# A decoder layer on eight cores: attention scores in column tiles of 32, whole-array turned outputs, sixteen probability slots, plain float32 keys

### What is the reference?

```python
# linear attention
q = softmax(x @ Wq, over each head's 64 dims) * SCALE;  k = softmax(x @ Wk, over tokens);  v = x @ Wv
context = einsum('bhdn,bhen->bhde', k, v);  out = einsum('bhde,bhdn->bhen', context, q)
x = layernorm(x + out @ Wo + bo)
# cross-attention, HEADS 16, HEAD_DIM 16
scores = einsum('bhnd,bhmd->bhnm', Q, K) * SCALE
attn = softmax(scores, axis=-1)
x = layernorm(x + einsum('bhnm,bhmd->bhnd', attn, V) @ Wo + bo)
# feed-forward, rank 64, d_ff 1024
x = layernorm(x + (gelu((x @ U1) @ V1 + b1) @ U2) @ V2 + b2)
```

### Which lines change?

The scores for maxima and for exps, and the turned maxima, are issued by `by_columns`: one product with 128 columns of weights becomes four with 32, each at its own column tile (the turned maxima take only the 8 or 16 columns in use). The turned outputs stay transposes of the whole array. The probabilities get sixteen slots, eight of them in an array that stage 1 leaves free. The keys are a plain float32 product of the raw inputs, so that their high and low splits and eight warm-up products go; the attention output's combined weights get their own array. The residual of the last chunk is put into `y` before the wait for the turned outputs, the last feed-forward product is written in two halves, and the order of the steps and of the loads is another on every engine (the lists are left out here but for their beginning).

```diff
+SLOTS = 16
+COLUMNS = 32
 STAGE1 = steps("""
-    ka 0, ka 1, ka 2, ka 3, k 0, k 1, k 2, k 3, V 0, ek 0, ek 1, V 1, q 0, ek 2, q 1, ek 3, q 2, V 2, V 3, q 3, ctx, qT 0,
+    ka 0, ka 1, ka 2, ka 3, k 0, k 1, k 2, k 3, V 0, V 1, q 0, ek 0, ek 1, ek 2, q 1, V 2, ek 3, V 3, q 2, q 3, ctx, qT 0,
...
 SP_ORDER = steps("""
-    load_wv, load_wvc, load_wq, load_v1, load_x, load_wkc, ones, load_c, load_woc, load_wo, load_wqc, kX 1, qX 0, qlo 0,
+    load_wv, ones, load_wqc, load_wq, load_c, load_wkc, load_v1, load_wo, load_wvc, load_x, kX 1, qX 0, qlo 0, qX 1,
...
-        wk_a, wq_a, wv_a = (sb(n, [P, 2, C, HID], F32R) for n in ("wk_a", "wq_a", "wv_a"))
+        G = sb("G", [P, 2, J, D], F32R)
+        wq_a, wv_a = (sb(n, [P, 2, C, HID], F32R) for n in ("wq_a", "wv_a"))
...
+        late_probs = big[:, 0:2].rearrange("p i t n -> p (i t) n")
...
+        def prob_slot(k):
+            return probs[:, k % SLOTS, :] if k % SLOTS < 8 else late_probs[:, k % SLOTS - 8, :]
...
+            def by_columns(dst, lhsT, rhs):
+                for first in range(0, lhsT.shape[1], COLUMNS):
+                    part = slice(first, min(first + COLUMNS, lhsT.shape[1]))
+                    last = mm(dst[part], lhsT[:, part], rhs, True, True, tile_position=(0, first))
+                return last
...
-            def k_product(j, c, n):
-                wp, xp = PARTS[n]
+            def k_half(j, c):
                 if j == 0:
-                    pe.wait_ge(wk_ready if wp else wk_hi, c + 1)
-                    pe.wait_ge(tok_lo if xp else tok_hi, c + 1)
-                return mm(psum.tile(("ka", j))[:, 0:N], wk_a[:, wp, c, tile(j)], tokT[:, xp, c, :], n == 0 and c == 0,
-                          n == 2 and c == C - 1)
-
-            def k_half(j, c):
-                for n in range(1 if c == 0 else 0, len(PARTS)):
-                    last = k_product(j, c, n)
-                return last
+                    pe.wait_ge(xT_loaded[c], 16)
+                    pe.wait_ge(wk_loaded[c], 16)
+                return mm(psum.tile(("ka", j))[:, 0:N], wk_raw[:, c, tile(j)], x_raw[:, c, :], c == 0, c == C - 1)
...
                 for _ in range(2 if u < WARM_UNITS else 1):
-                    last = mm(ps[:, 0:N], QS[ch][0:PROD, head, tile(t)], KS[0:PROD, head, :], True, True)
+                    last = by_columns(ps[:, 0:N], QS[ch][0:PROD, head, tile(t)], KS[0:PROD, head, :])
...
-                nc.tensor.transpose(ps[:].bitcast(BF16)[:, 0:P], m_split[:, u % 2, :], ident_b[:]).then_inc(psum.fills(name), 1)
+                rows = MAXROWS * GROUP * len(CHUNK_TILES[UNITS[u][0]])
+                by_columns(ps[0:rows, 0:P], m_split[:, u % 2, 0:rows], ident_b[:]).then_inc(psum.fills(name), 1)
...
-                    last = mm(ps[:, b * n:(b + 1) * n], KS[0:PROD + MAXROWS, head, tile(mc)],
-                              QS[ch][0:PROD + MAXROWS, head, :], True, True)
+                    last = by_columns(ps[:, b * n:(b + 1) * n], KS[0:PROD + MAXROWS, head, tile(mc)], QS[ch][0:PROD + MAXROWS, head, :])
...
-                if k >= 8:
-                    _, before, e_before = exp_order[k - 8]
+                if k >= SLOTS:
+                    _, before, e_before = exp_order[k - SLOTS]
...
-                nc.scalar.activation(probs[:, k % 8, :], psum.tile(name)[:], ACT.Exp).then_inc(psum.frees(name), 1)
+                nc.scalar.activation(prob_slot(k), psum.tile(name)[:], ACT.Exp).then_inc(psum.frees(name), 1)
...
-            def wk_high(c):
-                dve.wait_ge(wk_loaded[c], 16)
-                nc.vector.tensor_copy(wk_a[:, 0, c, :], wk_raw[:, c, :]).then_inc(wk_hi, 1)
-
-            def wk_low(c):
-                dve.wait_ge(wk_hi, c + 1)
-                nc.vector.tensor_tensor(wk_a[:, 1, c, :], wk_raw[:, c, :], wk_a[:, 0, c, :], ALU.subtract).then_inc(wk_ready, 1)
-
```

More of the change, by code:

```diff
@@ L108 @@
 STAGE1 = steps("""
-    ka 0, ka 1, ka 2, ka 3, k 0, k 1, k 2, k 3, V 0, ek 0, ek 1, V 1, q 0, ek 2, q 1, ek 3, q 2, V 2, V 3, q 3, ctx, qT 0,
-    kX 0, G, qT 1, kX 1, qT 2, o 0, o 1, o 2, x1T 0, qT 3, qX 0, vX 0, x1T 1, o 3, qX 1
+    ka 0, ka 1, ka 2, ka 3, k 0, k 1, k 2, k 3, V 0, V 1, q 0, ek 0, ek 1, ek 2, q 1, V 2, ek 3, V 3, q 2, q 3, ctx, qT 0,
+    kX 0, G, qT 1, kX 1, qT 2, o 0, o 1, o 2, x1T 0, qX 0, qT 3, vX 0, x1T 1, o 3, qX 1
 """)
 ATTENTION = steps("""
-    max 0 0, max 0 1, max 0 2, x1T 2, max 0 3, vX 1, max 1 0, max 1 1, max 1 2, turn_max 0, max 1 3, max 2 0, max 2 1,
@@ L114 @@
[L114 to L128, removed]
+    max 0 0, max 0 1, max 0 2, max 0 3, max 1 0, vX 1, max 1 1, turn_max 0, max 1 2, max 1 3, max 2 0, max 2 1, max 2 2,
@@ new lines @@
+    max 2 3, exp 0 0, exp 0 1, max 3 0, turn_max 1, x1T 2, exp 0 2, exp 0 3, av 0 0, max 3 1, max 3 2, av 0 1, av 0 2,
+    max 3 3, turn_max 2, qX 2, max 4 0, exp 1 0, max 4 1, exp 1 1, av 0 3, max 4 2, exp 1 2, max 4 3, exp 1 3, turn_max 3,
+    max 4 4, exp 2 0, av 1 0, max 4 5, av 1 1, exp 2 1, av 1 2, max 4 6, av 1 3, exp 2 2, max 4 7, exp 2 3, max 5 0,
+    av 2 0, av 2 1, max 5 1, exp 3 0, exp 3 1, max 5 2, turn_max 4, av 2 2, turn_o 0, max 5 3, exp 3 2, av 2 3, exp 3 3,
+    max 5 4, turn_o 1, max 5 5, av 3 0, max 5 6, av 3 1, av 3 2, max 5 7, exp 4 0, exp 4 1, max 6 0, av 3 3, exp 4 2,
@@ new lines @@
+    max 6 1, max 6 2, exp 4 3, turn_max 5, exp 4 4, av 4 0, max 6 3, exp 4 5, max 6 4, exp 4 6, av 4 1, max 6 5, exp 4 7,
+    max 6 6, max 6 7, exp 5 0, max 7 0, exp 5 1, av 4 2, exp 5 2, max 7 1, exp 5 3, av 4 3, turn_max 6, exp 5 4, max 7 2,
+    exp 5 5, turn_o 2, turn_o 3, max 7 3, exp 5 6, max 7 4, av 5 0, max 7 5, exp 5 7, max 7 6, av 5 1, exp 6 0, max 7 7,
+    exp 6 1, av 5 2, max 8 0, exp 6 2, max 8 1, exp 6 3, max 8 2, av 5 3, turn_max 7, exp 6 4, max 8 3, exp 6 5, turn_o 4,
+    oT 0, exp 6 6, max 9 0, av 6 0, exp 6 7, max 9 1, av 6 1, max 9 2, exp 7 0, exp 7 1, max 9 3, av 6 2, av 6 3,
@@ new lines @@
+    turn_max 8, max 10 0, exp 7 2, exp 7 3, turn_o 5, y 0, turn_o 6, exp 7 4, max 10 1, exp 7 5, max 10 2, av 7 0,
+    turn_max 9, exp 7 6, max 10 3, exp 7 7, av 7 1, av 7 2, exp 8 0, exp 8 1, max 11 0, av 7 3, max 11 1, exp 8 2,
+    max 11 2, exp 8 3, turn_o 7, turn_max 10, max 11 3, av 8 0, exp 9 0, exp 9 1, av 8 1, oT 1, exp 9 2, av 8 2, exp 9 3,
+    av 8 3, turn_max 11, y 1, x2T 0, exp 10 0, exp 10 1, av 9 0, av 9 1, av 9 2, av 9 3, exp 10 2, turn_o 8, exp 10 3,
+    av 10 0, av 10 1, exp 11 0, av 10 2, exp 11 1, av 10 3, x2T 1, x2T 2, exp 11 2, exp 11 3, f1 0, turn_o 9, av 11 0,
@@ L129 @@
+    av 11 1, av 11 2
 """)
 LAST = steps("""
-    av 11 0, av 11 1, av 11 2, av 11 3, turn_o 10, f2 0 0, turn_o 11, f2 0 1, f2 0 2, f2 0 3, f2 0 4, oT 2, f2 0 5,
-    f2 0 6, f2 0 7, y 2, f3 0, x2T 3, f4 0, f1 1, f4 1, f2 1 0, f2 1 1, f4 2, f3 1, f4 3
+    av 11 3, turn_o 10, f2 0 0, turn_o 11, f2 0 1, f2 0 2, f2 0 3, oT 2, f2 0 4, f2 0 5, f2 0 6, f2 0 7, y 2, f3 0,
+    f3_end 0, x2T 3, f4 0, f1 1, f4 1, f2 1 0, f2 1 1, f4 2, f3 1, f3_end 1, f4 3
 """)
 ACT_ORDER = steps("""
-    xT, k 0, k 1, k 2, k 3, wq, b1, ek 0, V 0, V 1, ek 1, ek 2, qexp 0, ek 3, wkc, cT, qexp 1, V 2, V 3, qexp 2, ctx, wvc,
@@ L136 @@
[L136 to L145, removed]
+    xT, k 0, k 1, wq, V 0, k 2, k 3, wkc, V 1, wqc, ek 0, cT, ek 1, qexp 0, wvc, ek 2, V 2, ek 3, v1, qexp 1, V 3, ctx,
@@ new lines @@
+    qexp 2, qT 0, kX 0, qexp 3, G, qT 1, qT 2, kX 1, b1, x1T 0, qX 0, qT 3, qlo 0, x1T 1, qX 1, vX 0, vX 1, turn_max 0,
+    qlo 1, exp 0 0, exp 0 1, turn_max 1, x1T 2, exp 0 2, turn_max 2, exp 0 3, exp 1 0, exp 1 1, exp 1 2, copy_o 0,
+    exp 1 3, turn_max 3, exp 2 0, exp 2 1, qX 2, copy_o 1, exp 2 2, exp 2 3, exp 3 0, turn_max 4, exp 3 1, copy_o 2,
+    exp 3 2, qlo 2, exp 3 3, exp 4 0, exp 4 1, copy_o 3, exp 4 2, exp 4 3, turn_max 5, exp 4 4, exp 4 5, exp 4 6, exp 4 7,
+    exp 5 0, exp 5 1, exp 5 2, exp 5 3, turn_max 6, exp 5 4, copy_o 4, exp 5 5, exp 5 6, exp 5 7, exp 6 0, exp 6 1,
@@ new lines @@
+    exp 6 2, exp 6 3, turn_max 7, exp 6 4, copy_o 5, exp 6 5, exp 6 6, exp 6 7, exp 7 0, exp 7 1, oT 0, turn_max 8,
+    exp 7 2, copy_o 6, exp 7 3, exp 7 4, exp 7 5, exp 7 6, exp 7 7, turn_max 9, exp 8 0, exp 8 1, copy_o 7, exp 8 2,
+    exp 8 3, turn_max 10, exp 9 0, exp 9 1, oT 1, exp 9 2, exp 9 3, copy_o 8, turn_max 11, x2T 0, exp 10 0, exp 10 1,
+    copy_o 9, exp 10 2, exp 10 3, exp 11 0, exp 11 1, x2T 1, x2T 2, exp 11 2, copy_o 10, exp 11 3, f1 0, copy_o 11,
+    f2 0 0, f2 0 1, f2 0 2, f2 0 3, oT 2, f2 0 4, f2 0 5, f2 0 6, f2 0 7, f3 0, x2T 3, f1 1, f2 1 0, f2 1 1, f3 1
@@ L146 @@
 """)
 DVE_ORDER = steps("""
[L148 to L156, removed]
@@ L157 @@
-    split_max 10, max 11 0, norm2 0, max 11 1, turn_o 7, max 11 2, max 11 3, split_max 11, y 1, turn_o 8, norm2 1,
-    turn_o 9, f1 0, turn_o 10, turn_o 11, y 2, norm2 2, f4 0, f4 1, norm3 0, f4 2, norm3 1, norm3 2, f4 3, norm3 3
+    xT, k 0, wv_hi 0, k 1, wv_hi 1, k 2, k 3, q 0, cT, krec, q 1, qsum 0, wkc, q 2, qsum 1, q 3, qsum 2, qT 0, kX 0,
```

(81 more changed lines are left out.)

### Where does the old version spend its time?

The page is one execution under the profiler, slowest core; times in us unless marked ns, Lnnn a source line. Parts: engine busy times, 40 slices in busy tenths (PEclk is TensorE's granted clock), DMA queues, the critical chain, the costliest instruction groups (busy, mean ns, idle before and its releaser), DMA issues.

```text
span 130.0 us, 2973 instructions; the slowest of 8 cores (129.3 to 130.0 us)
## 1 busy us (share of the span) xinstructions
PE 122.1 (94%) x1115; PEld 82.4 (63%) x1115; DVE 94.7 (73%) x227; ACT 77.5 (60%) x165; POOL 37.2 (29%) x45
## 2 busy tenths in 40 slices
PE   5989999999999899989999999999999999999960
PEld 2356688878898897246666445564456776864830
DVE  6277758994995649999999999999897351422771
ACT  3110995937822422368676969687878698972410
POOL 2003379456868730300005000002500134001431
PEclk9999999999999999999999999999999999999998
DMA  2999999200046930438002100000000000000022
GB/s 63 161 324 347 287 330 316 83 0 0 3 129 149 242 90 0 127 88 195 9 1 71 37 1 0 21 6 0 3 1 8 1 5 0 0 5 0 0 81 80
DMA packets 6327, 10.60 MB, mean 82 GB/s; under 512 B 906, under 2 KB 3242, under 8 KB 6314
## 3 DMA queue, kind: packets, MB, share of 16 engines
q1 hardware_dynamic: 6090, 9.90, 26.7%
q0 software_dynamic: 224, 0.52, 1.4%
HBM read 6.68 MB, written 0.52 MB: 55 GB/s over the span
## 4 chain that ended last, share of the span: by engine, by line
PE 79%; DVE 10%; DMA 4%; issue 2%; POOL 2%; POOLq 0%; ACT 0%; SPq 0%
PE ps_exp L513 23%; PE ps_work L513 19%; PE ps_av L513 13%; PE ps_wide L513 10%; PE ps_max L513 7%; DMA qw<-a_wk 4%; DVE mx L1140 4%; PE ps_work L516 3%; PE ps_exp L516 1%; DVE st L1084 1%; PE ps_max L516 1%; POOL rs L1285 1%; DVE x L1102 1%; DVE big L1205 1%; PE ps_work L701 1%
## 5 line engine op out<-in xcount | busy, mean ns | idle before, releaser
L952 ACT ACTIVATE probs<-ps_exp 128x512 f32<-128x512 f32 x64 | 35.8, 594 | 8.7 <-PE ps_exp L513 8.0
L1140 DVE TENSOR_REDUCE mx<-ps_wide 128x1 f32<-128x512 f32 x43 | 28.2, 682 | 0.8 <-PE ps_wide L513 0.4
L513 PE MATMUL ps_exp<-QS,KS 98*128 98x128 bf16 (+1 forms) x192 | 23.5, 238 | 0.0
L513 PEld LDWEIGHTS ps_exp<-QS,KS 98*128 98x128 bf16 x192 | 13.4, 97 | 10.4 <-issue 3.8
L513 PE MATMUL ps_av<-probs,vX 128*17 128x128 f32 (+1 forms) x384 | 18.8, 311 | 0.0
L513 PE MATMUL ps_wide<-KS,QS 96*128 96x512 bf16 x51 | 17.1, 381 | 0.1
L1140 DVE TENSOR_REDUCE mx<-ps_max 128x1 f32<-128x512 f32 x21 | 14.4, 683 | 0.6 <-PE ps_max L513 0.4
L513 PEld LDWEIGHTS ps_av<-probs,vX 128*17 128x17 f32 x384 | 8.4, 96 | 6.9 <-issue 4.4
L1285 POOL TENSOR_TENSOR rs<-var,minus_half 128x1 f32<-128x1 f32 (+1 forms) x6 | 3.7, 609 | 31.3 <-DVE var L1091 31.3
L1295 POOL DMA_DIRECT2D QS<-q_part x6 | 3.4, 567 | 20.7 <-ACT q_part L835 20.7
L513 PE MATMUL ps_max<-KS,QS 96*128 96x512 bf16 x25 | 8.9, 381 | 0.0
(11 more groups left out here) (209 smaller groups left out, 258.3 us busy)
## 6 DMA issues: line engine op xcount, KB each, us to landing
KS<-k_part SPq DMA_DIRECT2D x6, 256.0 KB, 3.9
k_part<-x_turned SPq DMA_DIRECT2D x2, 256.0 KB, 5.2
qw<-a_wk SPq DMA_DIRECT2D x2, 256.0 KB, 6.2
probs<-a_wv SPq DMA_DIRECT2D x1, 512.0 KB, 8.3
qw<-a_wq SPq DMA_DIRECT2D x1, 512.0 KB, 9.2
probs<-v_twice SPq DMA_DIRECT2D x1, 512.0 KB, 10.4
v_b_raw<-v_b SPq DMA_DIRECT2D x1, 512.0 KB, 10.7
x_s<-x SPq DMA_DIRECT2D x1, 512.0 KB, 12.0
```

The lines of the kernel that those rows point to most:

```text
L513: return nc.tensor.matmul(dst, lhsT, rhs, start=start, stop=stop, **kw)
L952: nc.scalar.activation(probs[:, k % 8, :], psum.tile(name)[:], ACT.Exp).then_inc(psum.frees(name), 1)
L1140: nc.vector.tensor_reduce(mx[:, u, m:m + 1], psum.tile(name)[:, 0:N], axis=AX.X, op=ALU.max)\
```

### How long did it take before?

| | before |
|---|---|
| median of 3 runs | 132.53 us (132.34 to 133.54) |
| the profiled execution | 132.08 us |
| its span on the slowest core | 130.0 us |
| TensorE busy | 122.1 us (94%) |
| VectorE busy | 94.7 us (73%) |
| ScalarE busy | 77.5 us (60%) |
| GpSimd busy | 37.2 us (29%) |

### What happened to the run time?

Run time went up by 10.7%.

| | before | changed |
|---|---|---|
| median | 133.0 us (132.34 to 133.54, 4 runs) | 147.03 us (146.72 to 147.71, 4 runs) |
| ratio | | 1.107, 95% interval 1.095 to 1.120 |
| the profiled execution | 132.08 us | 146.91 us |
| spans of its eight cores | 129.3 to 130.0 us | 127.9 to 131.1 us on six, 143.7 and 144.8 us on two |

The account below looks back on a forecast made before the run. TensorE bounds both ends, with VectorE as full between 50 and 100 us. From 132.5 us, minus 1.3 (keys), 2.2 (tiling changes) and 0.5 (sixteen slots), plus 0.5 (splitting), gives 129.0 us, range 125.5 to 133.0.

Parts of the forecast that it names:

- With plain float32 keys: minus 1.3 us: Chain at the start: eight unsplit key products from 6.7 us end at 13.8 instead of 15.1, saving 1.3 us.
- Net 2.2 us of TensorE: Attention: column tiles remove 6.6 us of changes between whole array and tiles, other whole-array work brings back 4.4.
- Pairs cannot pass faster than 27 ns: Rival, attention: 32 exp steps take 0.44 us each, plus 7 us of TensorE, about 135 us; slower by over 1%: 0.13.
- The 0.5 us that the sum charged for the splitting: Attention: four weight-load and product pairs per 128-column score cost about 0.5 us net, a third of the worst case.

### Why was the prediction wrong?

**The main cause: the clock granted to TensorE, not the length of the work.** The prediction added up terms at one clock. In the changed kernel the clock falls to 0.81 of full speed at 10.5 to 12 us, while the key products run, and it stays there to the end; a core that falls needs 144.0 us instead of 129.5 (means of 108 and 26 cores). Since the slowest core is the metric, one pair of cores is enough. The plain float32 keys alone bring it about: side by side on one chip, in the session in which the kernel before was nearly free of the fall, the share of core pairs that fell was 2 of 32 before, 23 of 24 with nothing but the plain keys put into the kernel before (149.05 us against 132.96), 20 of 20 with the whole change (146.8 us), and 10 of 20 with the whole change but split keys (146.33 us). Over three sessions the kernels with plain keys had 99 of 100 pairs low, the kernel before 22 of 104, the changed kernel with split keys 32 of 72. (In the first comparison, on which the 10.7% rest, the changed kernel had 11 of 24, at least one in each execution; the profiled execution of the kernel before had none, and its other times, up to 133.54 us, leave no room for one.)

For the time, though, the keys were enough and not needed: with the keys split again 16 of 18 executions still had a pair low and took 146 to 149 us. The kernel before had one in 17 of 26.

The Trainium skill, page "TensorE: Matmul & The Clock Gate", section "Seeing it yourself", describes a limit on peak current that takes a die to 13/16 of the clock, 0.8125, when several of its cores run matmuls, depends on the data and holds while the load lasts. The traces agree with the level (0.81) and with the holding on (to the end of 145 us). They differ on its reach: the page has the whole die, but here cores 6 and 7 stood at 0.82 beside 4 and 5 at 1.00 and 0.98, and in every other execution, too, the falls went by such pairs.

**"With plain float32 keys: minus 1.3 us."** This is the step that failed. The prediction had eight unsplit products start at 6.7 us, take 7.1 and so end at 13.8, where the values before began at 15.11. The eight products did take 7.05 us (5.58 to 12.63 on core 2). But four warm-up products (their results aren't used), 0.7 us, stay behind them, and the 15.11 was the end of the row before, not a start: on that core the first product of the values starts at 14.76. From the first key product to the first of the values it was 7.3 to 7.6 us before and 7.5 to 7.8 us in the changed kernel at full speed; the keys began at 6.46 and 6.38 in the mean, the values at 13.98 and 14.04. So the term was worth nothing in place of 1.3 us. Nor is there a gain at equal clock: at 0.82 the changed kernel took 144.0 us with plain keys and 144.1 with split ones, and the kernel before 146.1 with plain keys and 145.4 without. (At full speed the cores of the changed kernel took 129.5 us with plain and 130.8 with split keys. That this is again 1.3 us is luck; the two were measured in different sessions, and the stops described below were longer with split keys, up to 2.7 us.)

What the step left out is that these products go with the loss of the clock for the remaining 130 us. Two things differ on TensorE between plain and split keys (high and low parts, three products for one): the kind of product, and the stops of TensorE while it waits for the splits. In the profiled executions with split keys, 5 of 7 pairs fell where neither core had a stop between 2 and 10 us, and 1 of 13 where one had; with plain keys 12 of 15 and 9 of 9. With the split products the falls thus came almost only where TensorE had not stood still; with the plain ones the clock fell behind a stop as well. But the stops with plain keys all lie ahead of the first key product, and some of those with split keys lie between them, so that the two aren't told apart: no run took the stops from the split products on every core, or put stops between the plain ones. Why the clock falls stays open.

**"Net 2.2 us of TensorE", and its full credit in the sum.** This term missed as well. The tiles were to take away 6.6 us of changes between column tiles and the whole array and to bring back 4.4. The cost of a change was right, about 0.1 us. But at full speed the tiles alone, in the order of steps of before, were 0.9 us slower than the kernel before, and everything except the plain keys 1.0 us slower (130.8 against 129.8 us, means of 79 and 162 cores). The whole change took 129.5 us there: 0.3 us gained, where the sum had 3.5.

The order of the steps decides what the tiles are worth, and the prediction had no term for it. VectorE's 64 maxima (0.68 us each) and its other work fill the middle of the kernel. First and last start of the larger group of maxima, all at 0.82 of the clock: the kernel before with plain keys alone, whole-array scores; then the kernel before with column tiles alone (name xcount: min/median/max ns, first and last start us):

```profile
L1130 DVE TENSOR_REDUCE mx<-ps_wide x43: 678/682/693, 53.2 to 111.0; 128x1 f32<-128x512 f32 x43
```

```profile
L1148 DVE TENSOR_REDUCE mx<-ps_wide x43: 678/681/694, 53.4 to 111.0; 128x1 f32<-128x512 f32 x43
```

57.8 and 57.6 us: in the old order the tiles save next to nothing. In the new order, the same with one tile of 128 columns (whole-array scores), then the changed kernel:

```profile
L1150 DVE TENSOR_REDUCE mx<-ps_wide x43: 679/684/693, 54.2 to 114.3; 128x1 f32<-128x512 f32 x43
```

```profile
L1150 DVE TENSOR_REDUCE mx<-ps_wide x43: 678/683/693, 54.1 to 109.7; 128x1 f32<-128x512 f32 x43
```

60.1 and 55.6 us. The new order costs more with whole-array scores and less with tiles; the spans say the same, 149.8 us against 144.0, where the old order took 146.1 with either.

At full speed the same group took 50.0 to 50.8 us on the eight cores before. In the changed kernel there is something new: TensorE stands still once near 70 us, on core 5 for 1.69 us, without anything that the profile shows it waiting for. The group on core 0:

```profile
L1150 DVE TENSOR_REDUCE mx<-ps_wide x43: 679/681/692, 48.0 to 97.1; 128x1 f32<-128x512 f32 x43
```

49.1 us on core 0, the only one that hardly stopped near 70 us, and 50.1 on core 3 (49.1 to 99.2), which stood still for 1.14 us there. In the profiled execution the cores at full speed were busy on TensorE for 9.72, 9.17, 9.01, 8.71, 8.63 and 8.31 of the ten us from 65 to 75, and spanned 127.9, 128.8, 128.7, 129.9, 129.9 and 131.1 us: the more TensorE stood still there, the longer the core took. Core 0 was 1.9 us faster than the 129.8 of before, a little over half of the 3.5 us in the sum; the rest is most likely VectorE, busy for 9.64 of these ten us there, but no run shortened its work. That the stop is the fetching of instructions is likely and not shown. TensorE now has 1,907 products instead of 1,115, and the queue that loads instructions moved 15 packets instead of 9. The eight cores of the kernel before had no such stop, but neither had the changed kernel at 0.82 of the clock (busy for 25.00 of the 25 us from 55 to 80 on all sixteen such cores of its two later profiles), so that the number of instructions alone doesn't make it.

**"Pairs cannot pass faster than 27 ns", about 135 us.** This rival was wrong. Sixteen pairs of weight load and product for 128-column scores take 0.22 us, 14 ns each, as long as the four whole-array products they replace. The Trainium skill, "TensorEngine Tiling (Array Packing)", section "Key Properties", says that changing the tiling mode drains the engine and that different tiles load and multiply in parallel; the 0.11 us at each change and the unchanged 0.22 us agree with both. The 0.5 us that the sum charged for the splitting thus had nothing behind it.

**Range and chances.** The range, 125.5 to 133.0 us, held one clock for all eight cores, that of the trace of before. The sum had no term for the clock, and the way to slower that came true was not among those named. The kernel before has its falls too, 2 to 11 pairs in a session, and in one session its median was 147.65 us against 146.56 for the changed kernel; the 10.7% hold for an occasion on which it had few or none. What stays open is what sets how often the kernel before falls (11 of 44 and 2 of 32 pairs on the same chip, in two sessions), and whether the rest of the change adds to it: with split keys 7 of 28 pairs fell beside 11 of 44 before, but 15 of 24 beside 9 of 28 and 10 of 20 beside 2 of 32 in the other sessions. The tiles start some 40 us after the fall, so that it is hardly they; the splits earlier on VectorE and the new order of the loads weren't tried alone.
